# Routed rows of the last two groups in other buffers, weights computed ahead of places, and dummy products on TensorE

## What was changed

The normalised rows of groups 14 and 15 go to `xe` (the experts' input buffers) in place of `xn2`, with indices in two more columns of `sidx`, so `norm2` of these groups waits for no scatter. The gate weights are computed before the places, and the copy of the places to `place` stands behind the four scatters on GpSimd. TensorE gets dummy products (`keep_clock`, 512 columns, bf16): 4, 8 and 3 at three points of each of the last five steps of the first part, 12 before the experts, 48 behind them, and more in the last two groups of the third part.

```diff
@@ -280,7 +280,7 @@
         own = sb("own", [P, GT, E])
         onehot = sb("onehot", [P, GT + 1, E], BF16)
         top = sb("top", [P, GT])
-        sidx = sb("sidx", [P, 2, GT], I32)
+        sidx = sb("sidx", [P, 4, GT], I32)
 
 
         w1_sb = sb("w1_sb", [P, 2, F])
@@ -428,6 +428,14 @@
         def xgroup(g):
             return xs[:, bass.ds(g * GW, GW)]
 
+        def routed(g):
+
+            return xe if isinstance(g, int) and g >= NG - 2 else xn2
+
+        def slots_of(g, q):
+
+            return sidx[:, 2 + q if isinstance(g, int) and g >= NG - 2 else q, :]
+
         def one_row(v):
             return v.rearrange("(a n) -> a n", a=1)
 
@@ -657,10 +665,10 @@
                 hold(pool, weight_done, nth(g, 2, 2), consts)
                 if isinstance(g, int) and g == 0:
                     pool.wait_ge(filled, 16 * (E + 1))
-                pool.tensor_copy(place[:, tiles(g)], sidx[:, q, :]).then_inc(place_copied, 1)
-                for t in range(GT):
-                    pool.indirect_dma_start(out=slots_x, out_offset=bass.IndirectOffsetOnAxis(ap=sidx[:, q, t:t + 1], axis=0),
-                                            in_=xn2[:, q, t, :], in_offset=None).then_inc(scattered[q], 16)
+                for t in range(GT):
+                    pool.indirect_dma_start(out=slots_x, out_offset=bass.IndirectOffsetOnAxis(ap=slots_of(g, q)[:, t:t + 1], axis=0),
+                                            in_=routed(g)[:, q, t, :], in_offset=None).then_inc(scattered[q], 16)
+                pool.tensor_copy(place[:, tiles(g)], slots_of(g, q)).then_inc(place_copied, 1)
 
             def first_pass(at):
                 _, _, _, _, four, _, six = at
@@ -990,7 +998,7 @@
                 pe.wait_ge(ln2.applied[0], g + 1)
                 pe.wait_ge(kt_done, min(g + 5, NG) if isinstance(g, int) else g + 5)
                 for t in range(GT):
-                    last = pe.transpose(bank[1][:, t * P:(t + 1) * P], xn2[:, q, t, 0:D], ident[:, :])
+                    last = pe.transpose(bank[1][:, t * P:(t + 1) * P], routed(g)[:, q, t, 0:D], ident[:, :])
                 last.then_inc(xt2_ps, 1)
 
             def logits(g, half, q):
@@ -1016,6 +1024,13 @@
                               onehot[:, t:t + 1, :].to_broadcast([P, GT - t, E]), start=False, stop=False)
                 pe.matmul(cum, ones_f[:, :], carry[:, q:q + 1, :].to_broadcast([1, GT + 1, E]),
                           start=False, stop=True).then_inc(cum_ps, 1)
+
+            def while_idle(at, n):
+
+                here = [a[0] + s for s, a in enumerate(at) if a]
+                if all(isinstance(k, int) for k in here) and here[0] > NG:
+                    pe.wait_ge(qbd_done, NH * NG)
+                    keep_clock(0, n)
 
             def first_pass(at):
                 zero, one, two, three, _, five, six = at
@@ -1024,12 +1039,14 @@
                 if two:
                     turn_maxima(*two)
                 if six:
+                    while_idle(at, 4)
                     count_tokens(*six)
                 if one:
                     gate_products(*one)
                 if three:
                     head_values(*three)
                 if five:
+                    while_idle(at, 8)
                     turn_routed(*five)
                 if two:
                     decay_exponents(*two)
@@ -1041,6 +1058,7 @@
                 if one:
                     turn_a(*one)
                 if five:
+                    while_idle(at, 3)
                     logits(*five)
 
             over_groups(pe, NG, 7, first_pass)
@@ -1084,12 +1102,14 @@
 
             need(pe, hs_done, NG)
             need(pe, em_done, NG)
+            keep_clock(6, 12)
             turn_slots(0, 0, 0)
             expert_quad(0, first=True)
             with pe.Fori(1, E // 2 - 1) as quad:
                 expert_quad(quad)
             expert_quad(E // 2 - 1, last=True)
             down(NG - 1, 1, 1)
+            keep_clock(1, 48)
 
 
             def turn_queries3(g, half, q):
@@ -1142,7 +1162,7 @@
 
             def turn_rows4(g, half, q):
                 need(pe, xt4_done, g)
-                keep_clock(6, 3)
+                keep_clock(6, 3 if not isinstance(g, int) or g < NG - 2 else 6 if g < NG - 1 else 11)
                 pe.wait_ge(ln34.applied[1], g + 1)
                 for t in range(GT):
                     last = pe.transpose(bank[6][:, t * P:(t + 1) * P], xn4[:, t, :], ident[:, :])
@@ -1151,6 +1171,9 @@
             def product4(g, half, q):
                 if isinstance(g, int) and g == 0:
                     pe.wait_ge(bias_split, 8)
+                if isinstance(g, int) and g == NG - 1:
+                    pe.wait_ge(qp_done, NG)
+                    keep_clock(1, 4)
                 pe.wait_ge(xt4_done, g + 1)
                 need(pe, xo_done, g)
                 for t in range(GT):
@@ -1317,9 +1340,9 @@
                                   ALU.mult).then_inc(hs_done, 1)
 
             def norm2(g, half, q):
-                if not isinstance(g, int) or g >= 2:
+                if not isinstance(g, int) or 2 <= g < NG - 2:
                     dve.wait_ge(scattered[q], half * (16 * GT))
-                ln2.dve_apply(dve, g, 0, lambda t: xn2[:, q, t, 0:D], xtile(g))
+                ln2.dve_apply(dve, g, 0, lambda t: routed(g)[:, q, t, 0:D], xtile(g))
 
             def choose(g):
 
@@ -1350,14 +1373,14 @@
                 dve.wait_ge(slot_steps, g + 1)
                 need(dve, place_copied, g - 1)
                 with nc.allow_low_precision(reason="one of the eight is not zero, an integer below 2**17"):
-                    dve.tensor_reduce(sidx[:, q, :], own[:, :, :], AX, ALU.add).then_inc(slot_done, 1)
+                    dve.tensor_reduce(slots_of(g, q), own[:, :, :], AX, ALU.add).then_inc(slot_done, 1)
 
             def gate_weights(g, half, q):
 
                 dve.wait_ge(route_act, g + 1)
                 dve.tensor_reduce(total[:, :], spread[:, :, :], AX, ALU.add).then_inc(weight_done, 1)
                 dve.wait_ge(weight_done, nth(g, 1, 2))
-                dve.reciprocal(xn2[:, q, :, D], total[:, :]).then_inc(weight_done, 1)
+                dve.reciprocal(routed(g)[:, q, :, D], total[:, :]).then_inc(weight_done, 1)
 
             def place_all():
 
@@ -1405,8 +1428,8 @@
                     if isinstance(zero[0], int) and zero[0] == 2:
                         head_weights()
                 if six:
+                    gate_weights(*six)
                     find_places(*six)
-                    gate_weights(*six)
                 if three:
                     normalisers(*three)
                 if one:
```

## The program it belongs to

```python
# x: 128 x 64 x 128 float32, 8192 tokens of 128 values; ctx: the same shape; all layernorms over the last axis
x = x + tanh(g_xattn[0]) * mlstm(layernorm(x), ctx, ctx, ...)      # 4 heads of 32, 64 x 64 scores per sequence
x = x + tanh(g_ffn[0]) * moe(layernorm(x), wg, w1, b1, w2, b2)
x = x + tanh(g_xattn[1]) * attention(layernorm(x), ctx, ctx, mask, W1, b1, W2, b2)
x = x + tanh(g_ffn[1]) * (layernorm(x) @ CB.T * (SCB / 127) + bias)

# moe: E = 8 experts, 128 -> 512 -> 128, C = 1024 places each
gates = softmax(x @ wg)
idx = argmax(gates)                       # one expert for each token
locations = cumsum(one_hot(idx)) - 1      # its place in that expert's queue, over all tokens
keep = locations < C
h = gelu(dispatched @ w1 + b1)            # dispatched: the kept tokens' rows, by expert and place
out = gate * (h @ w2 + b2)                # brought back to the token's own row; zero where not kept
```

## Where the time went without the edit

| what | value |
|---|---|
| profiled execution, its own time | 577.31 us |
| its span in the profile | 575.5 us |
| TensorE busy | 478.4 us (83%), 3787 matmuls |
| VectorE, ScalarE, GpSimd busy | 333.2 us, 306.5 us, 217.1 us |
| first part | 0 to about 288.5 us (first load of `xe`) |
| second part | about 288.5 to 418.4 us |
| third part | 421.5 us (first gather) to the end |
| GpSimd gathers, L684 | x64, 98.8 us busy, mean 1544 ns of one |
| TensorE busy and granted clock, 250 to 260 us | 6.57 us, 0.87 |
| the same, 260 to 270 us | 3.95 us, 0.50 |
| the same, 270 to 280 us | 4.20 us, 0.50 |
| the same, 280 to 290 us | 3.55 us, 0.50 |
| the same, 290 to 300 us | 7.62 us, 0.59 |
| the same, 300 to 310 us | 9.27 us, 1.00 |
| the same, 420 to 430 us | 0.00 us, 0.56 |
| the same, 430 to 440 us | 3.19 us, 0.50 |
| the same, 440 to 450 us | 8.73 us, 0.58 |
| the same, 460 to 500 us | 33.84 us, 1.00 |
| the same, 560 to 576 us | 7.05 us, 0.75 |

### One profiled run, no edit

One profiled execution on the slowest core, in us unless ns is written; L12 is line 12 of the kernel. 1 busy time (PEld: TensorE's weight loads), 2 busy tenths in 40 slices (PEclk: granted clock), 3 DMA queues, 4 the chain that ended last, 5 costly groups with the idle time before them and its releaser, 6 DMA issues. The chain is left out here.

```text
span 575.5 us, 12773 instructions
## 1 busy us (share of the span) xinstructions
PE 478.4 (83%) x3787; PEld 358.4 (62%) x3787; DVE 333.2 (58%) x1455; ACT 306.5 (53%) x764; POOL 217.1 (38%) x210
## 2 busy tenths in 40 slices
PE   3589999999999999964469999999905788888884
PEld 2567787887877778843327777777702455665652
DVE  6335778877778777796322223333213667788772
ACT  4667666656566656331123333333204678888872
POOL 4301124434444435456500000000058888888400
PEclk9997778777787777795569999999965999999997
DMA  4973112222222111141122443343142556666531
GB/s 120 211 197 92 57 57 75 76 75 74 74 75 74 55 54 38 29 122 37 38 55 56 110 111 110 110 109 93 38 113 34 111 109 145 142 137 139 132 93 36
DMA packets 85067, 51.98 MB, mean 90 GB/s; under 512 B 7555, under 2 KB 78886, under 8 KB 85030
## 3 DMA queue, kind: packets, MB, share of 16 engines
q1 hardware_dynamic: 73766, 43.09, 27.3%
q0 software_dynamic: 11264, 8.43, 8.6%
HBM read 26.07 MB, written 16.91 MB: 75 GB/s over the span
## 5 line engine op out<-in xcount | busy, mean ns | idle before, releaser
L684 POOL DMA_INDIRECT s_xs<-slots_y,s_gidx x64 | 98.8, 1544 | 153.8 <-DMA slots_y<-s_ye 134.6
L814 ACT ACTIVATE s_ht<-heads,s_cols 128x512 f32<-128x512 f32 x64 | 44.0, 687 | 85.0 <-PE heads L1061 84.7
L147 ACT ACTIVATE s_xn<-s_xs,s_ln_shift,s_ln_rstd 128x128 f32 (+1 forms) x192 | 77.6, 481 | 15.6 <-DVE s_ln_shift L140 15.5
L662 POOL DMA_INDIRECT slots_x<-s_xn,s_sidx x64 | 62.8, 982 | 22.9 <-issue 22.9
L99 DVE BATCH_NORM_STATS2 s_ln_stats<-s_xs 128x6 f32 (+1 forms) x256 | 54.5, 279 | 25.8 <-DMA s_xs<-slots_y,s_gidx 20.3
L1061 PE MATMUL heads<-s_xet,s_w_sb 128*128 128x512 f32 x128 | 60.2, 615 | 1.7 <-DVE s_xet L1433 1.7
L1068 PE MATMUL bank<-s_w_sb,s_ht 128*128 128x128 f32 x512 | 59.9, 276 | 0.9 <-DVE s_ye L1442 0.9
L1068 PEld LDWEIGHTS bank<-s_w_sb,s_ht 128*128 128x128 f32 x512 | 58.5, 192 | 1.5 <-issue 1.5
L648 POOL TENSOR_TENSOR s_hs<-s_hs,s_head_w 128x512 f32<-128x512 f32 x16 | 20.3, 1268 | 95.0 <-DVE s_hs L1314 94.9
L960 PE MATMUL heads<-s_dec_r,s_dec_l 128*128 128x512 f32 x64 | 50.6, 938 | 2.0 <-DMA s_dec_r<-s_mrow 2.0
L985 PE MATMUL heads<-s_vaug,s_cw 64*64 64x33 f32 x1024 | 50.1, 270 | 0.1
(11 more groups left out here) (190 smaller groups left out, 934.5 us busy)
## 6 DMA issues: line engine op xcount, KB each, us to landing
slots_x<-s_xe SPq DMA_DIRECT2D x8, 516.0 KB, 8.2
s_xe<-slots_x SPq DMA_DIRECT2D x16, 258.0 KB, 3.0
s_xs<-in_x_dram SPq DMA_DIRECT2D x16, 256.0 KB, 3.0
s_ctxb<-in_ctx_dram SPq DMA_DIRECT2D x16, 256.0 KB, 3.2
s_kpt<-s_kt SPq DMA_DIRECT2D x16, 256.0 KB, 2.8
s_w_sb<-in_L_ffn_w_dram SPq DMA_DIRECT2D x16, 256.0 KB, 3.2
slots_y<-s_ye SPq DMA_DIRECT2D x16, 256.0 KB, 2.3
s_ctxv<-in_ctx_dram SPq DMA_DIRECT2D x16, 256.0 KB, 3.7
```

What stands on the lines that cost most here:

```text
L147: last = act.activation(out(t), tile(t), ACT.Identity, bias=self.shift[:, j:j + 1], scale=self.rstd[:, j:j + 1])
L662: pool.indirect_dma_start(out=slots_x, out_offset=bass.IndirectOffsetOnAxis(ap=sidx[:, q, t:t + 1], axis=0), in_=xn2[:, q, t, :], in_offse ...
L684: pool.indirect_dma_start(out=xs[:, n * D:(n + 1) * D], out_offset=None, in_=slots_y, in_offset=bass.IndirectOffsetOnAxis(ap=gidx[:, n:n + ...
L814: act.activation(ht[:, s_par, c, :], heads[:, c, :], ACT.Gelu_apprx_tanh, bias=col).then_inc(h_done, 1)
```

## A guess before measuring

The prediction saw the routing chain up to the last scatter, TensorE in the experts and 64 gathers in the third part as limits. Last scatter 4.5, experts' start 2.5 and end 1.2 sum to 8.2 us less: 567.5 us, range 562.5 to 573.

## Measured

Run time went down by 1.0%.

The kernel after takes 571.48 us (median of 17 runs, 569.72 to 574.05) against 577.97 us for the kernel before (17 runs, 572.66 to 581.04): ratio 0.9896, 95% interval 0.9872 to 0.9919, or 6.0 us less. The difference of the two medians is 6.5 us; wherever this text says how much less time a kernel took than the kernel before, it goes by the ratio. The profiled executions have spans of 575.5 and 569.7 us.

The account below looks back on a forecast made before the run.

Parts of the forecast that it names:

- The last scatter: End of the first part: wait and copy removed and TensorE at full clock end the last scatter 4.5 us earlier (3.5 to 5.5).
- The wait and the copy: End of the first part: group 15's norm2 waiting 2.32 us and the copy of places holding scatters 0.69 us both go.
- full clock in the logits, transposes and counts: Last three steps of the first part: logits fall from 1.87 to near 0.95 us, transposes and counts a little shorter.
- the next limit: End of the first part: GpSimd's 5.1 us of scatters per group become the last group's wait, losing part of the gain.
- The rival by which the dummies delay the chain: Last steps, first part: clock fails, 15 dummies delay routing 1 to 2 us a step; 579 us; slower by over 1%: 0.05.
- The experts' start: First `up` at full clock takes 3.70 us, not 6.10; 2.9 us with transposes, taken as 2.5 us, passed on whole.
- the clock should hold: Before the experts: twelve dummies end some 3 us before the first load lands; the clock elsewhere lasted about 4 us idling.
- The end: Kernel's end: last products take 1.16 us, not 2.08; 1.5 us with transposes and bias, dummies may retake 0.2; taken 1.2 us.
- The 48 dummies: Behind the experts: 10.4 us of dummies in 18 us of idling; gathers set the third part's pace, so no gain.

## Review

### Why the prediction was right, and where its terms were off

The forecast was 8.2 us less, 567.5 us, from three terms; measured were 6.0 us less, 571.48 us. Way, main place and rough size were right. Of the 4.0 us between 567.5 and 571.48 us, 2.3 us are no error of a term: the kernel before was taken at 575.7 us, the median of 3 runs, and the median of 17 was 577.97 us.

**The main cause.** About half of the gain is one wait taken away: group 15's second layernorm stood for the scatter of group 13, because both used the same buffer. With the buffers alone the kernel ran 3.2 us faster (ratio 0.9944, interval 0.9910 to 0.9979), and the stretch from the transposes of group 13's routed rows, ahead of the first row that goes elsewhere, to the end of the last scatter fell from 30.73 to 28.44 us. These 2.3 us are the length of the wait, which the profile before shows with 2.32 us. Nothing behind it can start before that scatter has landed, and so the whole of it arrives at the end. With buffers and order and no dummies the kernel was 3.0 us faster (0.9948), with the dummies alone 2.1 us (0.9964). The two add up to 5.1 us of the 6.0, and the rest is within the intervals.

**The last scatter, forecast 4.5 us, measured 3.4.** The wait and the copy were sized well: 3.0 us forecast, and 3.1 us measured from group 13's transposes on without any dummies. The step that failed is that full clock in the logits, transposes and counts of the last three steps would take about 1.5 us more off. It did not: without any dummies the stretch from the scores of group 14 to the end of the last scatter took 44.02 us, with all of them 43.96 us in one execution and 45.47 us in another with the same code there. Three things ate it. The dummies of the first two steps, in which TensorE still has scores and head values, delay what follows: from group 14's to group 15's scores it took 11.35 us in place of 10.01, and group 13's first scatter started 28.37 us after the scores of group 14 in place of 27.25. What the clock gave back behind the scores of group 15 was 1.4 us in the one execution (32.61 us in place of 34.02) and nothing in the other (34.11 us). The clock falls among the dummies although the engine works almost without a break (at 270.0 us in the kernel after), and then they themselves run at half rate ahead of the transposes: group 15's `norm2` was done at 272.77 us and its transposes started at 274.51 us, in the other execution 270.43 and 272.91 us. And GpSimd with its 5.1 us of scatters for each group is close behind as the next limit, which the forecast named: with dummies only in the last three steps twelve scatters followed each other in 15.2 us and the stage took 43.01 us, 1.0 us less than without any, in one execution. The rival by which the dummies delay the chain was thus real, but worth some 1.5 us in the stage, where it was put at 1 to 2 us a step. The copy behind the scatters and the new order were counted at 0.7 us and showed 0.8 us there (27.63 in place of 28.44 us) and nothing in the time that the runs can tell (ratio 0.9948 with them, 0.9944 without).

**The experts' start, forecast 2.5 us, measured 1.2.** The step that failed is that the clock should hold because it had lasted 4 us into idling elsewhere. The clock was at 1.2 GHz when the twelve dummies began, so that they took 4.83 us and not 2.6, and it rose only at about 287.1 us. They ended 0.95 us before the transposes, which ran at full clock, and the clock still fell at 290.5 us, early in the first `up` (5.37 us). In five executions with the 12 dummies the stretch from the last scatter to the first gather took 131.73 to 134.66 us, in three without them 134.61 to 134.95 us. With the step dummies left out, one execution got the full clock for the whole `up` (3.67 us), and that is the forecast size. What decides between them is left open. The Trainium skill, "TensorE: Matmul & The Clock Gate", section "What's actually happening", says that what the clock is set by runs freely and is not reset when a kernel starts, so that the point at which the clock changes varies; a first `up` of 3.67, 5.28, 5.37 and 6.17 us behind the same 12 dummies agrees with it, but no run here shows it to be the cause.

**The end, forecast 1.2 us, measured 1.9.** The products at the end took 0.98 us in the chain in place of 2.08, the transposes 0.66 in place of 1.03, the bias 0.23 in place of 0.44, as reckoned, and the four dummies ahead took back 0.2 us. With the dummies at the end the stretch from the last gather to the last addition took 32.1 to 32.6 us in five executions, without them 33.3 to 34.6 us in three, so 1.7 us in the mean. Not all of it is the last products' clock: from the start of group 15's last layernorm on ScalarE to the last addition it took 4.45 or 4.46 us in each of the five and 5.58 to 6.04 us in the three, 1.4 us less in the mean, near the forecast. The rest lies ahead of that layernorm, where the executions differ by 0.9 us, and no run assigns it.

**The 48 dummies, forecast nothing, measured nothing.** TensorE then idled 7.66 us still, the clock fell at about 427 us, before the third part's first product, and the gathers set the pace: 116.51 us with them, 116.56 us without.

### What to carry to other kernels

Before a barrier between stages, look for the last groups' waits on buffers that are free only once a transfer has landed. Any buffer of the next stage that lies idle till then can take them, and the gain passes whole. Dummy products pay where the engine really idles and real products follow at once (the end, 1.4 us); in a chain of small products they stand in the queue ahead of the real ones, and there 64 more matmuls of 512 columns in five steps (the last step has only four of them) brought nothing that the times can tell. Reckon what a held clock gives only up to the next engine's limit, and compare stages, not spans, since the part before the change moved by up to 5 us between executions.

### What the runs showed of the hardware

- The granted clock fell to 1.2 GHz while TensorE had work without a break: at 270.0 us in the kernel after, between matmuls that follow each other almost without idle time from 267.57 us on (1.46 us of idling lay ahead of them), and it rose again at about 273.5 us. In that stretch most of the real products have 8 to 40 columns. After the experts, with 512 and 128 columns behind it, it stayed at 2.4 GHz for 4.3 us of idling (416.9 to 421.2 us, before).
- A VectorE operation on 128x4 elements (L128) has a median of 164 ns and took 1254 ns before and 1782 ns after, once each. Both ended with a GpSimd multiplication on 128x512 elements in SBUF: before they ran from 262.54 and 262.52 us to 263.79 and 263.78 us, after to 265.33 and 265.30 us. The Trainium skill, "SBUF — State Buffer", section "SBUF: two separate sides", says that a VectorE operation with two SBUF inputs and a GpSimd operation that reads SBUF exclude each other for a whole instruction; the trace agrees in kind, and no run here isolates it.
- The part before the first changed place, code that is the same or nearly so in all kernels, took 234.94 to 240.23 us in eight profiled executions. The clock changes between its levels all through it. That the one is the cause of the other was not tried, but the spread (572.66 to 581.04 us for the kernel before) is of this size.
